# Adjacency loaded first, counts six blocks ahead of the products, chunks of four blocks, no loops

**Profile.** How to read it: one execution, slowest core, us unless ns; L and a number is a source line. 1 busy time by engine, 2 the same in 40 slices (tenths; PEclk the granted TensorE clock), 3 DMA queues, 4 the chain that set the end, 5 groups by cost and what they waited for, 6 DMA issues and landing times.

```text
span 239.5 us, 7478 instructions
## 1 busy us (share of the span) xinstructions
PE 222.2 (93%) x2452; PEld 180.4 (75%) x2452; DVE 208.2 (87%) x594; ACT 166.4 (69%) x283; POOL 29.7 (12%) x57
## 2 busy tenths in 40 slices
PE   6677957999999899999999999999999999999992
PEld 2565836888888688888887788888886788888881
DVE  4999947888899998889889988988899988888986
ACT  2457743777777577777777677777776677777770
POOL 6477079200000010000000000000000000000000
PEclk9999997999999999999999999999999999999999
DMA  5999997999999999999999999999999999999101
GB/s 127 287 351 308 331 341 199 290 334 327 352 350 280 303 305 337 342 339 346 345 351 250 303 313 330 340 334 336 354 319 300 244 366 334 343 343 347 66 3 44
DMA packets 71772, 70.75 MB, mean 295 GB/s; under 512 B 5502, under 2 KB 71294, under 8 KB 71758
## 3 DMA queue, kind: packets, MB, share of 16 engines
q1 hardware_dynamic: 71053, 68.67, 93.0%
q0 software_dynamic: 544, 1.87, 2.1%
q10 hardware_dynamic: 160, 0.03, 0.1%
HBM read 69.52 MB, written 1.05 MB: 295 GB/s over the span
## 4 chain that ended last, share of the span: by engine, by line
PE 75%; DVE 7%; DMA 6%; issue 4%; POOL 3%; ACT 2%; DVEq 0%; SPq 0%; POOLq 0%
PE acc_ps L611 31%; PE cnt_ps L600 21%; PE tr_ps L590 21%; DMA xb<-in_x 5%; DVE sums L482 2%; ACT wts L342 2%; DVE mask_t L386 1%; DVE mask_t L375 1%; DMA xs<-in_x 1%; DVE stat L406 1%; POOL sup L185 1%; POOL sp L189 1%; POOL sup L181 1%; PE cnt_ps L597 1%; POOL sp L183 0%
## 5 line engine op out<-in xcount | busy, mean ns | idle before, releaser
L342 ACT ACTIVATE wts<-cnt_ps 128x512 int16<-128x512 f32 x256 | 152.8, 597 | 56.1 <-PE cnt_ps L600 55.9
L611 PE MATMUL acc_ps<-sp,wts 128*128 128x192 bf16 (+1 forms) x1024 | 127.1, 247 | 1.5 <-DVE sums L482 1.5
L375 DVE TENSOR_SCALAR mask_t<-tr_ps 128x512 bf16<-128x512 bf16 x260 | 109.5, 422 | 21.3 <-PE tr_ps L590 5.1
L590 PEld LDWEIGHTS tr_ps<-ident_h,adj_sb 128*128 128x128 bf16 x1072 | 82.6, 98 | 34.4 <-DVE mask_t L375 1.5
L590 PE MATMUL tr_ps<-ident_h,adj_sb 128*128 128x128 bf16 x1072 | 103.9, 220 | 2.4 <-DVE mask_t L375 1.3
L600 PE MATMUL cnt_ps<-mask_t,cnt_w 128*128 128x512 bf16 x256 | 98.0, 383 | 4.7 <-DVE mask_t L386 4.2
L611 PEld LDWEIGHTS acc_ps<-sp,wts 128*128 128x128 bf16 x1024 | 81.6, 98 | 2.9 <-DVE sums L482 2.5
L386 DVE TENSOR_SCALAR mask_t<-wts 1x512 bf16<-1x512 int16 x248 | 72.8, 294 | 0.0
L600 PEld LDWEIGHTS cnt_ps<-mask_t,cnt_w 128*128 128x128 bf16 x256 | 25.1, 98 | 9.1 <-DVE mask_t L386 8.9
L288 POOL DMA_DIRECT2D out_x<-out_sb x3 | 1.7, 565 | 144.5 <-DVE out_sb L500 144.5
L482 DVE TENSOR_REDUCE sums<-acc_ps 128x128 f32<-128x384 f32 x16 | 8.1, 540 | 0.0
(11 more groups left out here) (62 smaller groups left out, 59.0 us busy)
## 6 DMA issues: line engine op xcount, KB each, us to landing
adj_sb<-in_adj SPq DMA_DIRECT2D x60, 1020.0 KB, 6.8
adj_sb<-in_adj SPq DMA_DIRECT2D x4, 1144.0 KB, 7.2
xb<-in_x POOLq DMA_DIRECT2D x1, 1024.0 KB, 12.8
out_x<-out_sb POOLq DMA_DIRECT2D x3, 256.0 KB, 5.6
xs<-in_x SPq DMA_DIRECT2D x2, 224.0 KB, 2.9
xs<-in_x SPq DMA_DIRECT2D x1, 448.0 KB, 3.9
out_x<-out_sb SPq DMA_DIRECT2D x2, 128.0 KB, 1.8
xs<-in_x SPq DMA_DIRECT2D x2, 30.0 KB, 2.9
```

The costliest lines, as they stand in the source:

```text
L342: act.activation(dst[:, cols].bitcast(I16), cnt_ps[0:dst.shape[0], g], ACT.Relu).then_inc(wts_ready, 1)
L375: return dve.tensor_scalar(dst[0:rows, g * GR:(g + 1) * GR], tr_ps[g][0:rows, 0:GR], 0.0, None, ALU.not_equal)
L590: last = pe.transpose(tr_ps[g][:, i * P:(i + 1) * P], words[:, :, 1], ident_h[:])
L611: last = pe.matmul(acc_ps[:, i // 2, (i % 2) * W3:(i % 2 + 1) * W3], lhs, rhs, start=first and i % 2 == 0, stop=True, skip_group_check=True)
```

**Starting point.**

| what | before |
|---|---|
| time, median of 3 runs | 241.04 us (240.41 to 241.11) |
| the profiled execution | 241.15 us, its span 239.5 us |
| TensorE matmuls busy | 222.2 us (93% of the span) |
| VectorE busy | 208.2 us (87%) |
| ScalarE busy | 166.4 us (69%) |
| POOL busy | 29.7 us (12%) |
| bytes moved | 70.75 MB, mean 295 GB/s |
| the chain that ended last | PE 75%, DVE 7%, DMA 6%, issue 4%, POOL 3%, ACT 2% |

**Task.**

```python
h = jnp.maximum(_layernorm(x, axis=-1), 0.0)      # eps = 1e-5
support = h @ weight                               # 64 x 64
mask = (adj != 0).astype(support.dtype)
rank = jnp.cumsum(mask, axis=1)
deg = rank[:, -1:]
k = jnp.minimum(deg, 100.0)
pos = rank - (deg - k)
w = mask * jnp.where(pos > 0, 0.5 ** (k - pos), 0.0)
return x + w @ support + bias
```

**Change tried.** All loops of the program are written out. The adjacency is requested first, its first chunk in three pieces, with x behind and between them (the first set of x goes through ScalarE's DMA queue); chunks are four blocks wide, still in four buffers, and each chunk is loaded as two transfers, one for each group, each of which waits only for its own group's transposes. x with the bias (xb) is requested from SyncE's queue behind the first four chunks. The weights of eight blocks are kept (SLOTS), and TensorE's products lag the counts by six blocks (LAG). The first block of a super-row has a count matrix of its own, so it needs no zero carry. The normalisation of x stands between the first units of each engine, centring, squaring, refining and splitting are on POOL, and so is the bias. The sums at the end of a super-row are spread over several units; the last six blocks' products are done accumulator by accumulator, each with its own sum and store.

```diff
-    CB = 2
-    BUFS = 4
+    ALL = BLOCKS + 1
+    STEPS = SUPERS * ALL
+    CB = 4
     CHUNKS = BLOCKS // CB
     CW = TAIL + CB * BC
-    LB = BUFS * CB
-    LOOPS = BLOCKS // LB
-    ALL = BLOCKS + 1
-    STEPS = GROUPS * ALL
+    BUFS = 4
+    LAG = 6
+    SLOTS = LAG + 2
...
+            def first_piece(i, b0, b1):
+                hi = N - b0 * BC - (1 if b0 else 0)
+                lo = N - b1 * BC - 1
+                at = slice(CW - (N - lo), CW - (N - hi))
+                sp_.dma_start(adj_sb[:, 0, :, at], rows_of(0, 0, GROUPS, lo, hi)).then_inc(piece_landed[i], 16)
+            def x_rows(i, b0, b1):
+                by_block = x[TAIL:N, :].rearrange("(b p) d -> p b d", p=BC)
                 for p0, p1 in ((0, 112), (112, BC)):
-                    sp_.dma_start(xs[1 + p0:1 + p1, 1 + blocks.start:1 + blocks.stop], by_block[p0:p1, blocks]
-                                  ).then_inc(x_landed[i], 16)
+                    sp_.dma_start(xs[1 + p0:1 + p1, 1 + b0:1 + b1], by_block[p0:p1, b0:b1]).then_inc(x_landed[i], 16)
+            first_piece(0, 0, 1)
+            first_piece(1, 1, 2)
+            x_rows(1, BLOCKS - 2 * LB, BLOCKS - LB)
+            first_piece(2, 2, CB)
+            x_rows(2, 0, BLOCKS - 2 * LB)
             sp_.wait_ge(x_zeroed, 2)
             sp_.dma_start(xs[0:TAIL, 0], x[0:TAIL, :]).then_inc(x_tail_landed, 16)
-            with sp_.Fori(0, SUPERS) as s:
-                row0 = sp_.snap(s * ROWS)
-                for c in range(CHUNKS):
-                    if c == BUFS - 1:
-                        free = STEPS
-                    else:
-                        free = (STEPS if c >= BUFS else 0) + GROUPS * CB * ((c - BUFS) % CHUNKS + 1)
-                    sp_.wait_ge(tr_done, s * STEPS + free)
-                    sp_.nop(nofuse=True)
-                    hi = N - c * CB * BC
-                    lo = 0 if c == CHUNKS - 1 else hi - CB * BC - 1
-                    rows = adj[bass.ds(row0, ROWS), lo:hi]
-                    sp_.dma_start(adj_sb[:, c % BUFS, :, CW - (hi - lo):CW], rows.rearrange("(p t) c -> p t c", p=P)
-                                  ).then_inc(adj_landed[c % BUFS], 16)
-            sp_.wait_ge(adj_landed[0], 16 * SUPERS * CHUNKS // BUFS)
-            sp_.sem_inc(adj_landed[0], 16)
-            for g in range(GROUPS):
-                t0 = (SUPERS - 1) * TILES + g * GT
-                sp_.wait_ge(last_sum, g + 1)
-                sp_.dma_start(out[N - ROWS:N, :].rearrange("(p t) d -> p t d", p=P)[:, g * GT:(g + 1) * GT],
-                              out_sb[:, t0 * D:(t0 + GT) * D].rearrange("p (t d) -> p t d", d=D)
+            for k in range(1, SUPERS * CHUNKS):
+                s, c = k // CHUNKS, k % CHUNKS
+                hi = N - c * CB * BC
+                lo = 0 if c == CHUNKS - 1 else hi - CB * BC - 1
+                if k == BUFS:
+                    sp_.dma_start(bias_sb[:], bias.rearrange("(a d) -> a d", a=1).broadcast_to([P, D])
+                                  ).then_inc(small_landed, 16)
+                    sp_.dma_start(xb[:].rearrange("p (s c) -> p s c", s=SUPERS),
+                                  x.rearrange("(s p t) d -> p s (t d)", p=P, t=TILES)).then_inc(small_landed, 16)
+                for g in range(GROUPS):
+                    if k >= BUFS:
+                        s0, c0 = (k - BUFS) // CHUNKS, (k - BUFS) % CHUNKS
+                        end = s0 * ALL + (BLOCKS if c0 == CHUNKS - 1 else (c0 + 1) * CB - 1)
+                        sp_.wait_ge(tr_done, units_to(end, g))
+                    sp_.dma_start(adj_sb[:, k % BUFS, g * GT:(g + 1) * GT, CW - (hi - lo):CW], rows_of(s, g, g + 1, lo, hi)
+                                  ).then_inc(adj_landed[g][k % BUFS], 16)
...
+            centre(0)
+            square(0)
+            centre(1)
+            centre(2)
+            square(1)
+            centre(3)
+            refine(0)
+            split(0, 0, slice(ALL - FIRST, ALL))
+            centre(4)
+            split(1, 0, slice(SETS[0][0], ALL - FIRST))
...
+            split(2, 1, of_set(1))
             for e in range(2, len(SETS)):
-                split(pool, 1, e, e, of_set(e)).then_inc(more_parts_ready, 1)
-            with pool.Fori(0, SUPERS - 1) as s:
-                row0, col0 = pool.snap(s * ROWS), pool.snap(s * (TILES * D))
-                pool.wait_ge(rows_summed, s + 1)
-                pool.nop(nofuse=True)
-                pool.dma_start(out[bass.ds(row0, ROWS), :].rearrange("(p t) d -> p t d", p=P),
-                               out_sb[:, bass.ds(col0, TILES * D)].rearrange("p (t d) -> p t d", d=D)
+                square(e)
+            refine(1)
+            for e in range(2, len(SETS)):
+                split(e + 1, e, of_set(e))
+            pool.wait_ge(small_landed, 32)
+            for s in range(SUPERS):
+                add_bias(s)
...
+            by_block = x[TAIL:N, :].rearrange("(b p) d -> p b d", p=BC)
+            for p0, p1 in ((0, 112), (112, BC)):
+                act.dma_start(xs[1 + p0:1 + p1, 1 + BLOCKS - LB:ALL], by_block[p0:p1, BLOCKS - LB:BLOCKS]
+                              ).then_inc(x_landed[0], 16)
...
+                    encode(m, g)
+                    if g == 0 and 1 <= m <= len(SETS):
+                        bring(m - 1)
+                    if g == 1 and m < len(SETS):
+                        rectify(m)
+                    if (m, g) == (3, 0):
+                        root(0)
+                    if (m, g) == (14, 0):
+                        root(1)
...
+            def norm_work(m, g):
+                if (m, g) == (0, 1):
+                    mean(1)
+                elif (m, g) == (1, 1):
+                    sum_squares(0)
+                    mean(2)
+                elif (m, g) == (2, 1):
+                    mean(3)
+                    sum_squares(1)
+                    variance(0)
+                elif (m, g) == (3, 1):
+                    mean(4)
+                    inverse(0)
+                elif g == 0 and m in (11, 12, 13):
+                    sum_squares(m - 9)
+                    if m == 13:
+                        variance(1)
+                elif (m, g) == (15, 0):
+                    inverse(1)
...
+                if 1 <= after <= 4:
+                    bank = after - 1
+                    dve.wait_ge(product_done[bank // 2], s + 1)
+                    sum_parts(bank).then_inc(acc_read[bank // 2], 1)
+                elif after in (6, 7):
+                    h = after - 6
+                    dve.wait_ge(acc_read[h], 2 * (s + 1))
+                    dve.wait_ge(x_biased, s + 1)
+                    t0 = s * TILES + h * GT
+                    dve.tensor_tensor(out_sb[:, t0 * D:(t0 + GT) * D], sums[:, h * GT * D:(h + 1) * GT * D],
+                                      xb[:, t0 * D:(t0 + GT) * D], ALU.add).then_inc(rows_summed, 1)
...
+                    if m + 2 < STEPS:
+                        mask(m + 2, g)
+                    norm_work(m, g)
+                    end_row(m, g)
+                    if m % ALL != BLOCKS:
+                        carry(m, g)
...
+            def products(m, g):
+                back = m - LAG
+                if back < 0:
+                    return
+                n, s = back % ALL, back // ALL
+                if n == 0 and s:
+                    if g == 1:
+                        pe.wait_ge(acc_read[0], 2 * s)
+                        group_product(back, 0)
+                    return
+                if back == 0 and g == 0:
+                    pe.wait_ge(sup_ready, len(SETS))
+                group_product(back, g)
+                if n == 1 and s and g == 0:
+                    pe.wait_ge(acc_read[1], 2 * s)
+                    group_product(back - 1, 1)
...
+            def norm_work(m, g):
+                if g == 1 and m < len(SETS):
+                    if m == 0:
+                        pe.wait_ge(ident_ready, 1)
+                    transpose_set(m)
+                if g == 0 and 1 <= m <= len(SETS):
+                    if m == 1:
+                        pe.wait_ge(w_landed, 32)
+                    multiply_set(m - 1)
...
+                    count(m, g)
+                    if m + 2 < STEPS:
+                        transpose(m + 2, g)
+                    products(m, g)
+                    norm_work(m, g)
+            for a in range(TILES // 2):
+                if a % 2 == 0:
+                    pe.wait_ge(wts_ready, units_to(STEPS - 1, a // 2))
+                for m in range(STEPS - LAG, STEPS):
+                    end = product(m, a // 2, (2 * a, 2 * a + 1))
+                end.then_inc(last_done, 1)
```

More of the change, by code:

```diff
@@ L55, in decayed_neighbour_layer @@
     XT = N // P
+    LB = 8
     SETS = [(b, LB) for b in range(ALL - LB, 0, -LB)] + [(0, 1)]
@@ L62, in decayed_neighbour_layer @@
     FIRST = 4
-    WARM_UPS = 9
-    POOL_SETS = (2, 3)
-    assert TAIL == 32 and BLOCKS % LB == 0
+    WARM_UPS = 6
+    assert TAIL == 32 and BLOCKS % LB == 0 and len(SETS) == 5
     ctx = ExitStack()
```

(274 more changed lines are left out.)

272 lines of the change are left out of this document (75 added, 197 removed).

**After the run.** The kernel now needs 3.4% more time.

The changed kernel takes 249.23 us (median of 4 runs, 248.59 to 249.43) where the kernel before took 241.07 us beside it: a ratio of 1.0336, 95% interval 1.0307 to 1.0366. The change costs about 8 us. The profiled execution has a span of 247.4 us.

The account below looks back on a forecast made before the run. It took TensorE to bound the kernel after a load-bound opening: 22 us, 193 us, 4 us and about 4.5 us gave a span near 224 us; 1.6 us above the span made 226, POOL waits 227 us, between 221 and 236.

Parts of the forecast that it names:

- 252 units at 0.76 to 0.77 us: From the counts of block 6 on: 252 units at TensorE's unchanged rate take 193 us.
- 4 us of late products: Near the end: the products of the last six blocks, 12 x 0.33 us, take 4 us.
- 4.5 us for the end: At the end of the kernel: the last sum and store take about 4.5 us.
- The new opening is bound by the loads, 22 us: Opening: 6.2 MB of adjacency and 1 MB of x at 357 GB/s must land before block 6's counts, at 22 us.
- 1 us added for POOL: Opening: a little for waits on POOL, which now centres, squares and splits there, raises 226 us to 227 us.
- The sums of a super-row hide behind the next counts: Changes of super-row: keeping eight blocks' weights hides VectorE's sums, removing most of some 2.5 us, three times.
- the unit of TensorE (0.76 us): Throughout: a count, four transposes and four products back to back, 0.21 + 0.22 + 0.33 us, stay as before.
- the 357 that the forecast took: Loads: a rate of 357 GB/s, at which all 71 MB take 199 us, leaving little room.
- The rival that the forecast thought strongest: TensorE behind POOL's longer list in the opening, then adjacency at 300 GB/s or less: 244 us; slower given 0.07.
- the row of that stretch: Profile row of the earlier kernel's opening: TensorE busy for only 6.04 of 10 us, taken as a slow opening.

**Why the prediction was wrong.**

The forecast was 227 us, faster by 14; the kernel became slower by 8. **The main cause of the measured outcome is POOL's longer list of work, by what it holds up.** The change gave POOL all squares of the normalisation, the rest of its centring, refining and splitting, and the bias; POOL is busy for 43.4 us instead of 29.7. With its late part left out and the last set's centring moved ahead of the split, the kernel took 238.65 us instead of 249.23, so these two places cost 10.6 us, more than the 8 us by which the change is slower. Not all of that is new, since the kernel before had most of the splitting on POOL as well. VectorE's carry, a small copy that each next count of TensorE waits for, shows how much is: its 248 carries took 72.8 us in the kernel before, 81.0 after the change and 70.6 without POOL's late work and with that centring moved, so 8.2 of these 10.4 us came with the change. What these 8.2 us of carries are worth in the kernel's time was not measured by itself. The late work was left out there and not moved; on another engine it would cost something again, which was not measured either.

The forecast's sum was a span near 224 us: 22 us until the counts of block 6, 193 us for 252 units at 0.76 to 0.77 us, 4 us of late products, 4.5 us for the end. The measured span is 247.4 us, and the 24 us between it and these terms lie in three of them.

- *"The new opening is bound by the loads, 22 us"*: wrong by 10 us; the counts of block 6 began at 32.0 us. The loads bind only until 12.3 us, where TensorE stood 2.2 us for the third piece of adjacency. After that the order of each engine's own list binds. VectorE's statistics of the normalisation stand ahead of its carries (0.68 and 0.60 us from 18.4 us on), and TensorE stood 3.0 us at the transposes of the last set of x, because POOL had refined and split the first blocks ahead of centring the last set, which takes 0.26 us. Moving that one operation ahead brought the counts of block 6 to 27.98 us and the time to 245.4 us, a gain of 3.8 us, give or take 2. The other 6 us of the opening are read from the chain and were not tried by a run.
- *"252 units at 0.76 to 0.77 us", with 1 us added for POOL*: the 38 units from 32.0 us on took 37.7 us instead of 38 x 0.77 = 29.3, so 8.4 us more. With POOL's late work left out the same units took 32.0 us, so some 5.7 of the 8.4 are that work's; the rest lies in the first units, in part at the lower clock, and where VectorE's statistics of the normalisation stand ahead of its carries, from 43 to 48 us. In that stretch POOL was busy for 25.55 of 37 us, and VectorE's carry took 0.4 to 1.16 us in most units instead of 0.28. The next count waits for the carry, and VectorE, with a mask of 0.42 and a carry of 0.28 us in a unit of 0.77, has no room for more. With POOL's late work left out the whole kernel took 243.1 us, 6.1 less; with 16 POOL operations added where POOL had been silent it took 254.2 us, 5.0 more, with a carry every 1.12 us, one for each POOL operation. Here the step that failed is the sum itself: it priced POOL as an engine that TensorE sometimes waits for, and not as one that slows VectorE.
- *"The sums of a super-row hide behind the next counts"*: they do not. A super-row takes 52.82 us, as before (52.74), with or without POOL's work: some 2.1 us more than 66 x 0.77 = 50.7, three times, about 6 us. The lead of six blocks gives TensorE counts to do meanwhile, but the sums run on VectorE ahead of the carry that the next count needs: four units take 1.0 us each there (sums at 91.5, 92.5, 93.5 and 94.5 us), and TensorE's products still wait for the sums that free their accumulators, 2.7 us in all in six waits, where they waited 1.5 us in the kernel before. That it is VectorE's time that can't be hidden is argued from the trace, not tried.

10 + 8.4 + 6 make 24.4 us, and the end was 0.5 us shorter than its 8.5 (from the last count at 239.4 us to 247.4). That closes the sum to within 0.5 us.

What held: the unit of TensorE (0.76 us) and the loads, which ran at 381 and 383 GB/s from 30 to 50 us, more than the 357 that the forecast took. The rival that the forecast thought strongest named POOL's longer list in the opening, but joined it to loads at 300 GB/s as the larger part; after the opening the loads waited for the transposes, not the other way round.

The kernel before was also not as slow in its opening as the forecast took it to be. TensorE was idle for 4 of the 10 us from 30 us on, but its units had run since 17.6 us, and they came to a near stop only from 31.7 to 37.2 us, so there was less to gain than the row of that stretch suggested.

Neither the written-out loops nor the chunks of four blocks are needed to explain the loss: a super-row takes the same 52.8 us with them. No run took either back.

**What to carry to other kernels.**

Work is not free because its engine is idle. Before moving work to POOL, look at what VectorE does at that time: an operation of VectorE on the critical chain that is held to the end of each POOL operation runs at POOL's pace (1.12 us here) and not its own. And when fill-in work goes between the units of a chain, order each engine's list by who waits for it: 0.26 us of centring placed behind 4 us of other work cost some 4 us.

A lead between two stages hides a wait only if the engine that makes the wait has room; here VectorE had 0.07 us a unit (0.77 less 0.42 for the mask and 0.28 for the carry).

**What the runs showed of the hardware that was not expected.**

Even a carry of one partition (1 x 512) is held to the end of a POOL operation: it took 0.86 us instead of 0.28 under multiplications that came every 1.12 us, whereas the mask, 128 partitions out of PSUM, kept its 0.42 us. The one wait of 3.0 us cost more than itself: TensorE's clock was granted at the lower level for part of the time after it (0.83 from 30 to 40 us; four products took 0.85 us instead of 0.49), and without the wait it stayed at the upper (1.00 in the same stretch).
